# Layer 2's experts: routing weights applied to the inner activations, and one PSUM accumulation for each token tile

## The edit

The shared experts are computed first (`ORDER2`). The routing weights of the chunk (`comb2`, tokens along the partitions) are transposed by TensorE into a tile of 8x512 (`combt`), and for each routed expert a matmul with a broadcast column of the identity spreads its row over 128 partitions in PSUM. VectorE multiplies the inner activations by it in a second operation. The ten down-projections of a token tile are then accumulated in one PSUM bank, and x receives one addition for each token tile.

```diff
+        combt = A(6400, 512)
+        ORDER2 = (8, 9, 0, 1, 2, 3, 4, 5, 6, 7)
...
 (TensorE)
-                for m in range(M2):
-                    if m >= 2:
-                        eng.wait_ge(f2_hm, M2 * k + m - 1)
+                for t, m in enumerate(ORDER2):
+                    if t >= 2:
+                        eng.wait_ge(f2_hm, M2 * k + t - 1)
                     for r in range(2):
                         for kt in range(KT):
-                            ins = mm(bank(2 * (m % 2) + r), gu[:, kt, m, r, :], x[:, kt, :], start=kt == 0, stop=kt == KT - 1)
+                            ins = mm(bank(2 * (t % 2) + r), gu[:, kt, m, r, :], x[:, kt, :], start=kt == 0, stop=kt == KT - 1)
                     ins.then_inc(f2_g, 1)
+                    if t == 2:
+                        eng.wait_ge(f2_cb, k + 1)
+                        for i in range(TI):
+                            ins = eng.transpose(psum[0:E2, 4, i * P:(i + 1) * P], comb2[0][:, i, :], ident)
+                        ins.then_inc(f2_ct, 1)
+                        eng.wait_ge(f2_cs, k + 1)
+                    if m < E2:
+                        mm(bank(4 + m % 2), ident[0:E2, m:m + 1].broadcast_to([E2, P]), combt[0:E2, :],
+                           start=True, stop=True).then_inc(f2_bc, 1)
                 front(next_front(n))
                 stack(stack_of(n))
                 eng.wait_ge(f2_hm, M2 * (k + 1))
                 down = w2("down", M2)
-                for y in range(TI * 9):
-                    i, e = y // 9, y % 9
-                    if y >= 5:
-                        eng.wait_ge(f2_x, TI * 9 * k + y - 4)
-                    ms = (8, 9) if e == 8 else (e,)
-                    for m in ms:
-                        ins = mm(psum[:, y % 5, 0:D], hm2[:, m, i * P:(i + 1) * P], down[:, m, :], start=m == ms[0], stop=m == ms[-1])
+                for i in range(TI):
+                    for m in range(M2):
+                        ins = mm(psum[:, i, 0:D], hm2[:, m, i * P:(i + 1) * P], down[:, m, :], start=m == 0, stop=m == M2 - 1)
                     ins.then_inc(f2_y, 1)
...
 (ScalarE)
                     act(sg2[:, m % 2, :], bank(2 * (m % 2)), ACT.Silu).then_inc(f2_sg, 1)
+                    if m == 2:
+                        eng.wait_ge(f2_ct, k + 1)
+                        act(combt[0:E2, :], psum[0:E2, 4, :], ACT.Copy).then_inc(f2_cs, 1)
...
 (VectorE)
-                for m in range(M2):
-                    eng.wait_ge(f2_sg, M2 * k + m + 1)
-                    tt(hm2[:, m, :], sg2[:, m % 2, :], bank(2 * (m % 2) + 1), ALU.mult).then_inc(f2_hm, 1)
-                    gather_steps(gather.take(STEPS["ffn2"][1][m]))
+                eng.sem_inc(f2_cb, 1)
+                for t, m in enumerate(ORDER2):
+                    eng.wait_ge(f2_sg, M2 * k + t + 1)
+                    u = bank(2 * (t % 2) + 1)
+                    if m >= E2:
+                        tt(hm2[:, m, :], sg2[:, t % 2, :], u, ALU.mult).then_inc(f2_hm, 1)
+                    else:
+                        own.link(tt(hm2[:, m, :], sg2[:, t % 2, :], u, ALU.mult))
+                        eng.wait_ge(f2_bc, E2 * k + m + 1)
+                        tt(hm2[:, m, :], hm2[:, m, :], bank(4 + m % 2), ALU.mult).then_inc(f2_hm, 1)
+                    gather_steps(gather.take(STEPS["ffn2"][1][t]))
                 front(next_front(n))
                 gather_steps(gather.take(STEPS["ffn2"][3]))
                 stack(stack_of(n))
-                for y in range(TI * 9):
-                    i, e, K = y // 9, y % 9, TI * 9 * k + y
-                    eng.wait_ge(f2_y, K + 1)
-                    if e:
-                        eng.wait_ge(f2_x, K)
-                    src = psum[:, y % 5, 0:D]
-                    ins = add_x(c, i, src) if e == 8 else stt(
-                        x_sb[:, c * TI + i, :], src, comb2[0][:, i, e:e + 1], x_sb[:, c * TI + i, :], ALU.mult, ALU.add)
-                    ins.then_inc(f2_x, 1)
-                    if e == 8:
-                        gather_steps(gather.take(STEPS["ffn2"][2]))
+                for i in range(TI):
+                    eng.wait_ge(f2_y, TI * k + i + 1)
+                    add_x(c, i, psum[:, i, 0:D]).then_inc(f2_x, 1)
+                    gather_steps(gather.take(STEPS["ffn2"][2]))
```

More of the change, by code:

```diff
@@ L243, in build @@
             sem(s) for s in ("f2_lg", "f2_sc", "f2_g", "f2_sg", "f2_hm", "f2_y", "f2_x"))
+        f2_cb, f2_ct, f2_cs, f2_bc = (sem(s) for s in ("f2_cb", "f2_ct", "f2_cs", "f2_bc"))
         f3_lg, f3_ls, f3_ex, f3_gt, f3_gp, f3_gs, f3_b, f3_y, f3_x = (
```

## What the kernel has to compute

```python
x = x + _L2_xattn_ref(_layernorm(x), ctx_1024, ...)
x = x + _L2_ffn_ref(_layernorm(x), ...)

def _L2_ffn_ref(x, ...):
    shared_out = _swiglu(x, ws_gate, ws_up, ws_down)       # inner width 2 x 128
    scores = sigmoid(x @ gate_weight.T)
    topk_w, topk_idx = top_k(scores, 2)
    topk_w = topk_w / (topk_w.sum(-1) + 1e-20) * 2.5
    combine = einsum('tk,tke->te', topk_w, one_hot(topk_idx, 8))
    g = einsum('th,eih->tei', x, w_gate)
    u = einsum('th,eih->tei', x, w_up)
    y = einsum('tei,ehi->teh', silu(g) * u, w_down)
    return einsum('te,teh->th', combine, y) + shared_out
```

## Where the time went without the edit

| what | value |
| --- | --- |
| median of 3 timed runs | 2024.53 us |
| lowest and highest of them | 2021.17, 2032.82 us |
| profiled execution, span from first to last instruction | 2025.4 us |
| TensorE matmul busy | 1400.9 us (69%) |
| VectorE busy | 1255.7 us (62%) |
| GpSimd busy | 533.8 us (26%) |
| ScalarE busy | 415.0 us (20%) |
| mean granted TensorE clock | 0.822 |

### One profiled run, no edit

How to read it: one execution, slowest core, us unless ns; L and a number is a source line. 1 busy time by engine, 2 the same in 40 slices (tenths; PEclk the granted TensorE clock), 3 DMA queues, 4 the chain that set the end, 5 groups by cost and what they waited for, 6 DMA issues and landing times.

```text
span 2025.4 us, 16984 instructions
## 1 busy us (share of the span) xinstructions
PE 1400.9 (69%) x5070; PEld 728.6 (36%) x5070; DVE 1255.7 (62%) x4181; ACT 415.0 (20%) x711; POOL 533.8 (26%) x560
## 2 busy tenths in 40 slices
PE   4566689976736556465627657837737788898998
PEld 2233346543312323222313233323414354344544
DVE  3445533433858878886887888878877244321675
ACT  1323341113113122131204203212210411100110
POOL 1000000000057246254426745753740000011000
PEclk8777789988958867786857877867877899999999
DMA  6433300250198468558686996996863102120000
GB/s 137 116 37 53 52 26 1 29 92 12 31 188 185 90 147 193 102 140 194 133 192 174 193 166 154 191 187 120 195 138 52 44 0 68 34 66 27 11 11 21
DMA packets 101196, 202.63 MB, mean 100 GB/s; under 512 B 27568, under 2 KB 65328, under 8 KB 99952
## 3 DMA queue, kind: packets, MB, share of 16 engines
q0 software_dynamic: 40960, 134.25, 29.8%
q1 hardware_dynamic: 60144, 67.30, 17.9%
HBM read 185.58 MB, written 15.73 MB: 99 GB/s over the span
## 4 chain that ended last, share of the span: by engine, by line
PE 39%; DVE 26%; DMA 17%; POOL 7%; issue 5%; ACT 3%; SPq 1%; ACTq 0%; DVEq 0%
DMA bufB<-scr_queries 8%; POOL ring L1539 7%; DVE m L1199 5%; PE psum L693 4%; DMA ring<-in_table,rowid 3%; PE psum L752 3%; DVE x_sb L1048 3%; PE psum L597 3%; PE psum L763 3%; DMA scr_queries<-bufB 2%; PE psum L523 2%; DVE ring L1043 2%; PE psum L634 2%; PE psum L606 2%; PE psum L663 2%
## 5 line engine op out<-in xcount | busy, mean ns | idle before, releaser
L1539 POOL DMA_INDIRECT ring<-in_table,rowid x512 | 508.9, 994 | 764.5 <-DVE prob L1332 329.7
L495 PE MATMUL psum<-bufB 112*128 112x154 bf16 x768 | 109.5, 316 | 224.9 <-DMA bufB<-scr_queries 184.2
L1048 DVE SCALAR_TENSOR_TENSOR x_sb<-ring,ew,x_sb 128x256 f32<-128x256 f32 x512 | 246.5, 481 | 5.0
L1043 DVE CUSTOM_DVE_ANT_0 ring<-xg,ring 128x256 f32<-128x256 f32 x512 | 212.8, 416 | 13.8 <-DMA ring<-in_table,rowid 13.8
L495 PEld LDWEIGHTS psum<-bufB 112*128 112x128 bf16 x768 | 78.6, 132 | 257.3 <-issue 191.0
L1525 POOL TENSOR_TENSOR x_sb<-x_sb,wattn 128x256 f32<-128x256 f32 x32 | 22.0, 721 | 539.8 <-ACTq L276 286.9
L1199 DVE TENSOR_REDUCE m<-psum 128x6 f32<-128x924 f32 x96 | 103.0, 1115 | 86.9 <-PE psum L495 82.0
L663 PE MATMUL psum<-xt,wf 128*128 128x512 f32 x320 | 148.4, 619 | 10.2 <-DVE bufA L1354 9.0
L1127 DVE TENSOR_TENSOR x_sb<-x_sb,psum 128x256 f32<-128x256 f32 x128 | 50.3, 418 | 125.4 <-PE psum L606 45.6
L817 ACT ACTIVATE thalf<-dots 128x4 f32<-128x4 f32 x128 | 26.2, 205 | 452.8 <-DVE dots L1043 452.1
L693 PE MATMUL psum<-wf,xt 128*128 128x512 f32 x256 | 114.3, 603 | 1.1 <-DVE x_sb L1425 1.0
(11 more groups left out here) (225 smaller groups left out, 2252.8 us busy)
## 6 DMA issues: line engine op xcount, KB each, us to landing
bufB<-scr_queries SPq DMA_DIRECT2D x84, 256.0 KB, 10.0
scr_queries<-bufB SPq DMA_DIRECT2D x12, 768.0 KB, 3.7
ring<-in_table,rowid POOLq DMA_INDIRECT x512, 5.8
wf<-in_ffn SPq DMA_DIRECT2D x1, 3848.0 KB, 21.9
wattn<-in_attn SPq DMA_DIRECT2D x3, 1282.0 KB, 7.6
bufB<-scr_keys SPq DMA_DIRECT2D x42, 80.0 KB, 5.2
ring<-in_ffn SPq DMA_DIRECT2D x1, 2696.5 KB, 22.2
bufA<-scr_roll SPq DMA_DIRECT2D x4, 592.0 KB
```

What stands on the lines that cost most here:

```text
L495: ins = mm(psum[:, pair + z, at:at + S], queries[0:MROW, h, i * P:(i + 1) * P], keys(b)[0:MROW, h, 0:S], start=True, stop=True)
L1043: return eng.tensor_tensor_reduce(row, xg[c % 3][:, i, :], row, 1.0, 0.0, ALU.mult, ALU.add, dots[:, g % 4, j:j + 1])
L1048: return stt(x, ring[:, GRP * (g % (RING // GRP)) + j, D:2 * D], ew[:, g % 4, j:j + 1], x, ALU.mult, ALU.add)
L1539: eng.indirect_dma_start(ring[:, s * GRP + j, :], None, io["table"], bass.IndirectOffsetOnAxis(ap=rowid[c % 3][:, at + j:at + j + 1], axis ...
```

## A guess before measuring

The prediction took where the additions end to decide, with TensorE the limit in the last chunk: +8 us in the first two chunks, -5 in the third, +10.5 in the last, +13.5 in sum, 2038 us (2020 to 2055 in 8 of 10 cases).

## Timing with the edit

Run time went up by 1.0%.

| | before | after |
| --- | --- | --- |
| median of 5 runs | 2024.53 us | 2047.07 us |
| lowest and highest | 2021.17, 2032.82 us | 2039.25, 2057.95 us |
| ratio to before, 95% interval | | 1.0104 (1.0077 to 1.0132) |
| profiled execution: own time; span | not timed; 2025.4 us | 2057.95 us; 2055.8 us |
| VectorE busy | 1255.7 us | 1216.9 us |

The kernel became slower by 1.0%, about 21 us by the ratio and 22.5 between the medians, although VectorE works 39 us less. The times of the kernel before are of five runs too. The profiled execution of after is the slowest of its five; a second profile of the same kernel spans 2046.4 us.

What follows compares the result with a forecast made beforehand.

Steps and rivals of the forecast that it cites:

- the additions are hidden in the first two chunks: First two chunks: additions end at 1209 us, queries return from DRAM only at 1214.5, so nothing is won there.
- the wait for gathered rows absorbs part of the longer gate and up stage: Before the queries' transfer: the phase waits for gathered rows to 1174.8 us, absorbing part of the longer stage.
- the gather, early by 15 us, might run ahead for good and save 10 us a chunk: Three chunks: next chunk's row wait shrinks some 10 us each, about 2005 us; faster by over 0.5% had chance 0.15.
- The 4 us a chunk, 8 us in all, for a later stage and the collision: First two chunks: longer gate and up stage, and rows fetched while queries are read, estimated 4 us a chunk, +8 us.
- The 5 us to be won in the third chunk: Third chunk: additions set the end, 1556.5 us; without them transfer or TensorE ends at about 1551, -5 us.
- The 10.5 us lost in the last chunk: Last chunk, TensorE the limit: broadcasts 7.2 us, transposes and copy wait about 2.5, second multiplication 0.8; down-projections stay: +10.5 us.
- The sum: Whole kernel: all terms together +13.5 us, giving 2038 us.

## Looking back

### Why the prediction had the direction right and the size too small

- **The main cause.** Two costs make the loss of about 20 us. Without the scaled additions VectorE frees the slots of the ring (the buffer of gathered rows) about 18 us sooner behind the start of the queries' transfer (6.7 us behind it, where it was 24.9), so GpSimd issues rows while the next chunk's queries are on their way through DRAM: in the first chunk a read of queries took 16.4 us instead of 9.9 (median of seven; in a second profile only 11.1), and the last one 21.4 in both profiles instead of 14.6. With those rows held back, and nothing else changed, the kernel took 2034.47 us instead of 2046.95. And in the last chunk, where TensorE is the limit, the broadcasts of the routing weights and what belongs to them cost 10.4 us: with the weights left out alone the kernel took 2037.58 us. With both, rows held back and weights left out, it took 2023.71 us, against 2027.46 for the kernel before.
- **That the additions are hidden in the first two chunks** held. In the first they ended at about 1209 us, and the queries came back at 1214.5. With additions, broadcasts and collision all gone the ratio to before was 0.9991 (0.9970 to 1.0013).
- **That the wait for gathered rows absorbs part of the longer gate and up stage** held; it absorbed all. The stretch ahead of the transfer took 76.6 us after and 77.2 before in the first chunk, 80.4 and 81.0 in the second.
- **That the gather, early by 15 us, might run ahead for good and save 10 us a chunk,** was named as the way to a faster kernel, and did not come true. GpSimd did go on 18 us sooner, but the stretches ahead of the transfers of the first three chunks, 77.2, 81.0 and 86.5 us before, were 76.6, 80.4 and 86.5 after, and 76.3, 82.1 and 86.0 with the weights left out, where no broadcast stood in the way either. A second profile of the changed kernel has 76.5, 78.5 and 83.8, so at most 2.7 us in a chunk.
- **The 4 us a chunk, 8 us in all, for a later stage and the collision** were too small. The mechanism was right, the size was an estimate that no row carried. The stage came no later, so all of it was the collision: the two transfers grew by 7.1 and 4.8 us in one profile, by 3.7 and 5.9 in another. The rows moved beside the first transfer had doubled, from 1.66 to 3.50 MB. The Trainium skill, "DMA: Bandwidth & Descriptors", section "Issuing engines are not separate DMA queues", says that transfers issued by different engines run on the same 16 DMA engines and interleave. The trace agrees: SyncE's reads went from 9.9 to 16.4 us beside GpSimd's rows.
- **The 5 us to be won in the third chunk** are the step that failed. It was said that without the additions the stage ends at about 1551 us. But the queries left VectorE at 1535.2 us, and in the kernel before itself their last read landed at 1556.2, where the additions ended at 1556.5: 0.3 us were to be won. In the changed kernel the same way took 22.6 us (1550.20 to 1572.84), with no gathered row in flight, and the stretch grew from 31.1 to 32.3. The chain named the additions because they came last, not because the transfer had slack.
- **The 10.5 us lost in the last chunk** were measured as 8.0, by two errors that partly cancel. From the first gate pass to the first down-projection it took 55.6 us where it had taken 43.9, 11.7 more: a broadcast took 1.05 us, eight of them 8.4, where 7.2 was expected. The down-projections were expected to stay at 21.5 us, because 36 passes had taken 9.70 us before; they took 17.82 us for all 80, and their stage 18.4 us instead of 22.1, which gives 3.7 back. Those 9.70 us had a granted clock of 0.81, and behind them the passes were slower still at the full clock, with VectorE nearly always busy, as the windows below show.
- **The sum** was 8 - 5 + 10.5 = 13.5 us. In the same order the first profile has 11.9, 1.2 and 8.0, less 1.2 in the stretches ahead: 19.9 us, beside timed differences of 22.5 and 19.5 us. The span of that profile is 30.4 us longer: 12.5 us lie ahead of the first expert phase (5.7) and behind the last (6.8), where the code is the same, and the attentions between were 2.1 us shorter. In the other four profiles the part behind the last expert phase was longer than before by 1.7 to 4.9 us. Some stretches in it ran at a lower granted clock (0.96 in the first 80 us of it after, where it was 1.00 before); whether the change has a part in that was not tried and stays open.

The windows of the last chunk's down-projections (window, its us, busy time and count of TensorE, its weight loads, VectorE, ScalarE and GpSimd, then granted clock, DMA share, GB/s), before:

```profile
1653.90:1663.60 9.70, 9.70 (x37) 8.20 (x37) 6.61 (x14) 0.60 (x1) 0.00 (x0) 0.81 0.00 0
1663.60:1676.00 12.40, 10.59 (x44) 7.14 (x44) 10.27 (x22) 0.00 (x0) 0.00 (x0) 1.00 0.00 0
```

And of the changed kernel:

```profile
1681.10:1690.00 8.90, 8.90 (x41) 7.78 (x40) 0.42 (x1) 0.60 (x1) 0.00 (x0) 0.94 0.00 0
1690.00:1699.10 9.10, 8.98 (x42) 7.59 (x40) 0.93 (x3) 0.00 (x0) 0.00 (x0) 1.00 0.01 2
```

In the second window of before the clock is at its full level and TensorE still needs 12.40 us for 44 passes, 0.28 each, while VectorE is busy for 10.27 of them. In that kernel a pass has to wait until an addition has freed one of five PSUM banks, and in the changed one it does not. The changed kernel needs 9.10 / 42 = 0.22 us a pass. A rate taken from the first window of before is neither the one nor the other.

### What to carry to other kernels

Work that ends before a transfer does can't be won, and it may be what keeps other traffic away from that transfer: before removing it, look which engine was waiting for it, and what that engine will issue into the freed time. Where a chain names what came last, look for what came just ahead of it, and price the removal only down to that. A pass rate read from a stretch with a lowered clock, or with a consumer that holds the banks, is no steady rate.

### What the runs showed of the hardware

- The broadcast matmuls contract over 8 rows only, and yet a pass of 512 columns took 1.05 / 2 = 0.52 us, where one over 128 rows took 3.63 / 8 = 0.45. The short contraction made no pass cheaper, and its weight load took 182 ns beside 191. The Trainium skill, "TensorE: Matmul & The Clock Gate", sections "Back-to-back issue gap" and "LDWEIGHTS (loading the stationary operand)", counts the one by the columns of the free dimension and the other by the columns of the weights, not by contraction rows. The trace agrees as far as neither fell with the rows; the 0.07 us more a pass stay unexplained.
- The queries' way through DRAM and back (2.62 MB moved) took 21.0 us in the kernel before and 22.6 in the changed one with no gathered row beside it (third chunk), and in the first chunk 27.0 us in the kernel before, beside 1.66 MB of rows, and 34.0 in the changed one, beside 3.50 MB. Alone, the seven reads of 256 KB took about 18 us (1554.4 to 1572.7 us of after), 100 GB/s, with the DMA engines 97% busy, so there was little room for rows beside them.
- After a pause for the layer norm TensorE was granted 0.50 of its clock in the transposes (1603.72 to 1606.40 us of before), 1.2 of 2.4 GHz. The gate and up passes behind them had 0.80 on average over their first 8.4 us (1609.90 to 1618.30) and 1.00, 2.4 GHz, in the 27.90 us after that.
